# Slices between the loads of x, and the scatters of the fills behind the clearing of borders and rows

### What does this kernel compute?

```python
x = _layernorm(x + gnn0(x, edges, W1, b1, W2, b2))            # 4 layers: x = relu((x + sum of sources) @ W1 + b1) @ W2 + b2
x = _layernorm(x + gnn1(x, edges, edge_type_8, W, root, bias))    # mean over each of 8 relations
x = _layernorm(x + gnn2(x, edges, edge_type_16, weight, comp, ...))
x = _layernorm(x + gnn3(x, edges, edge_type_8, W, gates, ...))
# in gnn2: 16 relation matrices mixed from 8 bases
w_rel = (comp @ weight.reshape(B, D_NODE * D_OUT)).reshape(R, D_NODE, D_OUT)
```

### What was edited?

The slices 0 to 3 are asked for between the loads of x; the later slices keep their order, but other ones fall to each layer, so that the last three follow the third search at once. The scatters of moved edges come behind all slices. The borders and the last rows are cleared next, and only then come the 44 scatters of the fills, the second half of them waiting for the first. In the last turn of the last pass one gather of the second group counts on a semaphore of its own, so that TensorE's first group waits for that tile alone.

```diff
-EARLY_SLICES = (range(0, 4), range(4, 7), range(7, 16), ())
+EARLY_SLICES = (range(4, 9), range(9, 12), range(12, 16), ())
...
+            hold(sp, peak_set, 1)
+            peak_sp = load_peak(mybir.EngineType.SP)
+            sp.sem_inc(slice_out, 1)
             sp.wait_ge(flushed, WINDOWS + FBANKS)
...
+            def basis(z):
+
+                sp.wait_ge(slice_step, z * SLOPS + 1)
+                sp.dma_start(sl_in, g2w[:, :, z * SL:(z + 1) * SL].rearrange("b d o -> d b o")).then_inc(basis_in, 16)
+
+            def mixed(z):
+
+                sp.wait_ge(slice_step, (z + 1) * SLOPS + 1)
+                sp.dma_start(wrel[:, :, z * SL:(z + 1) * SL].rearrange("r d o -> d r o"), sl_out).then_inc(slice_out, 16)
...
-                        if z == 2 and not general:
+                        if z == 6 and not general:
...
             with sp.Else():
+                x_chunk(2)
+                x_chunk(3)
+                basis(0)
+                for c in range(4, CH - 1):
+                    x_chunk(c)
+                    mixed(c - 4)
+                    basis(c - 3)
+                mixed(CH - 5)
+                basis(CH - 4)
+                last_x_chunk()
+                sp.wait_ge(xt_ps, CH - 1)
+                matrices(0)
+                mixed(CH - 4)
...
-                                                ).then_inc(msgs_in[third_of(ph, u)][c], 16)
+                                                ).then_inc(msgs_in[third_of(ph, u)][2 if ph == 3 and u.last() and c == 1 and j == 0 else c], 16)
...
+            def last_rows_cleared():
+                pool.wait_ge(low_free, 2)
+                nc.gpsimd.memset(xn[:, BLOCKS - 1, :], 0.0).then_inc(xpad_set, 1)
...
-                slices(0, 2)
+                slices(0, 6)
                 pool.wait_ge(late_counted, LISTS_SET)
...
+                slices(6, 7)
                 pool.wait_ge(ends_in, ENDS_IN + NONE_OUT)
                 pool.dma_start(firsts_b, first_list.partition_broadcast(P)).then_inc(edges_in, 16)
-                slices(2, 4)
+                slices(7, 9)
                 pool.wait_ge(late_counted, NODES_SET)
                 found_rows(lambda b: sixteen[:, b, :], lambda b: eighths, row_i)
-                slices(4, 7)
+                slices(9, 12)
                 pool.wait_ge(late_counted, EIGHTS_SET)
                 found_rows(lambda b: eight[:, b, :], lambda b: dst[0:E // 8 * 8].rearrange("(r e) -> r e", e=8), row_i)
-                for n in range(SWAPPED // 4):
-                    edges_part(n)
-                slices(7, 9)
+                slices(12, 13)
                 pool.wait_ge(late_counted, HOLES_SET)
                 pool.wait_ge(loops_in, (LISTED + 2 * LN) * 16)
                 found_rows(lambda b: found[:, b:b + 1], lambda b: edge_codes, row_i)
+                slices(13, 16)
+                for n in range(SWAPPED // 4):
+                    edges_part(n)
+                pads()
+                last_rows_cleared()
                 pool.wait_ge(loops_in, (LISTED + 3 * LN) * 16)
-                filled(0)
-                slices(9, 16)
-                pads()
+                holes_filled(0)
+                codes_filled(0)
                 pool.wait_ge(edges_out, (SWAPPED + KINDS_OF_LIST) * 16)
                 pool.wait_ge(loops_in, (LISTED + 3 * LN + KINDS_OF_LIST) * 16)
-                filled(1)
+                holes_filled(1)
+                codes_filled(1)
                 passes(False)
```

More of the change, by code:

```diff
@@ L790, in _, with x_chunk @@
             sp.dma_start(b2c, g0b2.rearrange("l d -> d l")).then_inc(bias_in, 16)
+            hold(sp, peak_set, 1)
+            peak_sp = load_peak(mybir.EngineType.SP)
+            sp.sem_inc(slice_out, 1)
             sp.wait_ge(flushed, WINDOWS + FBANKS)
-            for c in range(2, CH - 1):
+            def x_chunk(c):
                 if c >= 4:
@@ L796, in _, with last_x_chunk @@
                 sp.dma_start(unc[:, c % 2, :, :], x[c * KB:(c + 1) * KB].rearrange("(b p) f -> p b f", p=P)).then_inc(xc_in[c % 2], 16)
[L797 to L801, removed]
+            def last_x_chunk():
+                sp.wait_ge(xpad_set, 1)
+                sp.dma_start(unc[0:LASTN, (CH - 1) % 2, 0, :], x[(BLOCKS - 1) * P:N]).then_inc(xc_in[(CH - 1) % 2], 16)
+            def basis(z):
[4 more added lines that the diff above has]
+                sp.dma_start(wrel[:, :, z * SL:(z + 1) * SL].rearrange("r d o -> d r o"), sl_out).then_inc(slice_out, 16)
             def matrices(l):
@@ L817, in layers @@
                                 sp.dma_start(by_place(holes[g]), no_hole.bitcast(I32).rearrange("p (h i) -> p h i", h=LISTS)).then_inc(ends_in, 16)
[L818 to L821, removed]
+                        basis(z)
+                        mixed(z)
                     if l < LAYERS - 2:
@@ L828, in layers @@
                         sp.dma_start(wrow, g0b2[l + 1:l + 2].rearrange("l d -> (l d)").partition_broadcast(P)).then_inc(wmat_in, 16)
-            sp.wait_ge(xt_ps, CH - 1)
-            matrices(0)
             with sp.If(peak_sp > 0):
+                for c in range(2, CH - 1):
+                    x_chunk(c)
+                last_x_chunk()
+                sp.wait_ge(xt_ps, CH - 1)
+                matrices(0)
                 layers(True)
@@ L1177, in passes @@
                     pads()
-                pool.wait_ge(low_free, 2)
-                nc.gpsimd.memset(xn[:, BLOCKS - 1, :], 0.0).then_inc(xpad_set, 1)
+                    last_rows_cleared()
                 for ph, table, idx, weight in ((1, table1, idx8, w1), (2, table2, tile16, w2), (3, table3, idx8, None)):
@@ L1217, in emptied_tile, with holes_filled, codes_filled @@
                     return (LB + b) * TPT + EMPTY_AT
-                def filled(h):
-                    of_half = [(h * KINDS_OF_LIST + g, g) for g in range(KINDS_OF_LIST)]
-                    for b, g in of_half:
+                def holes_filled(h):
+                    for g in range(KINDS_OF_LIST):
+                        b = h * KINDS_OF_LIST + g
                         pool.indirect_dma_start(holes[g], bass.IndirectOffsetOnAxis(ap=slot_c[:, b:b + 1], axis=0), pairs[:, b, :].bitcast(I32), None
                                                 ).then_inc(edges_out, 16)
-                    for b, g in of_half:
+                def codes_filled(h):
+                    for g in range(KINDS_OF_LIST):
+                        b = h * KINDS_OF_LIST + g
                         pool.indirect_dma_start(loop_codes[g], bass.IndirectOffsetOnAxis(ap=node_i[:, b:b + 1], axis=0), found[:, b:b + 1], None
                                                 ).then_inc(loops_in, 16)
-                slices(0, 2)
+                slices(0, 6)
                 pool.wait_ge(late_counted, LISTS_SET)
@@ L1716, in sums @@
                             landed(t, 0)
-                        landed(t, 1)
+                        if t.last():
+                            pe.wait_ge(msgs_in[third_of(ph, t)][2], msgs_upto(ph, t, 2) - 16 * SIZES[2] + 16)
+                        else:
+                            landed(t, 1)
                     elif c == 1:
-                        if not t.last():
+                        if t.last():
+                            pe.wait_ge(msgs_in[third_of(ph, t)][1], msgs_upto(ph, t, 1) - 16)
+                        else:
                             landed(t, 2)
```

### What does the profiler show before the change?

How to read it: one execution, slowest core, us unless ns; L and a number is a source line. 1 busy time by engine, 2 the same in 40 slices (tenths; PEclk the granted TensorE clock), 3 DMA queues, 4 the chain that set the end, 5 groups by cost and what they waited for, 6 DMA issues and landing times.

```text
span 2306.2 us, 32953 instructions
## 1 busy us (share of the span) xinstructions
PE 1442.8 (63%) x7450; PEld 963.7 (42%) x7451; DVE 1130.3 (49%) x2967; ACT 594.9 (26%) x1667; POOL 1440.0 (62%) x1645
## 2 busy tenths in 40 slices
PE   3776989998918677777787645554545443334343
PEld 2332444544404556566665434333333333233232
DVE  7888123312137476667667666555555422222222
ACT  1776000000000333333333245444444100000000
POOL 6000047776470577777777677777777777777775
PEclk7888999999959888988889867667666665655656
DMA  1000031000315533333333322222222222222221
GB/s 34 0 0 10 13 24 11 8 4 2 6 22 51 121 92 111 110 94 111 111 110 93 111 61 80 80 78 79 79 80 80 72 57 55 56 56 56 56 56 46
DMA packets 144797, 137.09 MB, mean 59 GB/s; under 512 B 98987, under 2 KB 116501, under 8 KB 141563
## 3 DMA queue, kind: packets, MB, share of 16 engines
q0 software_dynamic: 43264, 79.81, 13.5%
q1 hardware_dynamic: 101435, 56.15, 10.2%
HBM read 90.44 MB, written 45.45 MB: 59 GB/s over the span
## 4 chain that ended last, share of the span: by engine, by line
POOL 47%; issue 18%; PE 15%; ACT 5%; DMA 5%; DVE 4%; another core or an unknown queue 3%; ACTq 1%; POOLq 1%; SPq 0%; DVEq 0%
POOL adj L1113 42%; PE acc L1456 9%; ACT adj L1857 4%; PE acc L1729 3%; DMA adj<-table,adj 2%; DMA node_rep<-in_L_gnn_weight_dram 2%; POOL node_rep L1059 1%; POOL edges L1070 1%; POOL node_rep L1063 1%; POOL gw L1214 1%; PE acc L1343 1%; ACTq L1850 1%; DVE adj L2801 0%; ACT adj L1916 0%
## 5 line engine op out<-in xcount | busy, mean ns | idle before, releaser
L1113 POOL DMA_INDIRECT adj<-table,adj x788 | 750.8, 953 | 244.2 <-issue 232.8
L1729 PE MATMUL acc<-adj 128*128 x1672 | 324.7, 367 | 392.2 <-DMA adj<-table,adj 206.5
L1113 POOL DMA_INDIRECT adj<-tablex,adj x416 | 395.5, 951 | 200.3 <-issue 126.5
L1729 PEld LDWEIGHTS acc<-adj 128*128 128x128 f32 x1672 | 293.7, 269 | 445.8 <-issue 445.4
L1456 PE MATMUL acc<-adj,feat 128*128 (+1 forms) x2100 | 417.5, 360 | 24.6 <-issue 24.4
L1916 ACT ACTIVATE adj<-adj 128x128 f32<-128x128 f32 x810 | 258.0, 391 | 440.0 <-DMA adj<-tablex,adj 271.6
L1654 PE MATMUL acc<-adj 128*128 128x128 f32 x1664 | 246.3, 311 | 103.1 <-ACT adj L1916 80.4
L2146 DVE TENSOR_TENSOR adj<-acc,drel 128x768 f32<-128x768 f32 (+1 forms) x148 | 139.7, 946 | 334.1 <-PE acc L1729 333.6
L1654 PEld LDWEIGHTS acc<-adj 128*128 128x128 f32 x1664 | 231.9, 222 | 141.8 <-issue 141.6
L1456 PEld LDWEIGHTS acc<-adj,feat 128*128 (+1 forms) x2100 | 188.6, 99 | 241.7 <-issue 43.6
L1059 POOL TENSOR_TENSOR node_rep<-node_rep,compb 128x128 f32<-128x128 f32 x128 | 55.8, 436 | 326.6 <-DMA node_rep<-in_L_gnn_weight_dram 317.7
(11 more groups left out here) (437 smaller groups left out, 1616.7 us busy)
## 6 DMA issues: line engine op xcount, KB each, us to landing
table<-adj SPq DMA_DIRECT2D x24, 1024.0 KB, 4.1
table<-adj SPq DMA_DIRECT2D x25, 512.0 KB, 2.8
adj<-table,adj POOLq DMA_INDIRECT x790, 2.5
adj<-tablex,adj POOLq DMA_INDIRECT x416, 2.6
table<-adj SPq DMA_DIRECT2D x25, 64.0 KB
out_dram<-adj SPq DMA_DIRECT2D x24, 64.0 KB, 1.6
temp<-in_x_dram SPq DMA_DIRECT2D x4, 256.0 KB, 3.1
wrel<-node_rep SPq DMA_DIRECT2D x16, 64.0 KB
```

What stands on the lines that cost most here:

```text
L1113: pool.indirect_dma_start(ring[:, p_, 0:D], None, rows_, bass.IndirectOffsetOnAxis(ap=gidx[:, p_:p_ + 1], axis=0)).then_inc(msgs_in[third_ ...
L1729: last = nc.tensor.matmul(acc[:, bass.ds(blk[s], width)], hot[:, c, j, :], ring_flat[:, bass.ds(place[s], width)], start=False, stop=True, ...
```

### How fast was the old version?

| what | value |
|---|---|
| median of 3 runs | 2307.55 us (2303.91 to 2308.65) |
| the profiled execution's own time | 2307.87 us |
| span of the profile | 2306.2 us |
| mean granted clock of TensorE | 0.78 |
| PE busy | 1442.8 us (63%) |
| DVE busy | 1130.3 us (49%) |
| ACT busy | 594.9 us (26%) |
| POOL busy | 1440.0 us (62%) |
| chain that ended last: POOL | 47% of the span |
| chain: issue, PE | 18%, 15% |

### What was predicted before the run?

The prediction took TensorE's dense layers as the bound where the change acts, with the passes afterwards following GpSimd's gathers. It summed 2307.5 - 49 (TensorE's wait) - 1 (split semaphore) = 2257 us, range 2247 to 2281.

### Faster or slower?

Faster: a run takes 2.2% less time than it did.

| | before | changed |
|---|---|---|
| median | 2308.1 us (2303.91 to 2309.36) | 2256.51 us (2254.08 to 2258.71) |
| span of the profile | 2306.2 us | 2257.0 us |

The ratio is 0.9779, with a 95% interval of 0.9762 to 0.9797: 2.2% faster, some 51 us. The page of the changed kernel has one instruction more (32954 and 32953) and nearly the same busy times; only the span is clearly shorter.

The account below looks back on a forecast made before the run.

Parts of the forecast that it names:

- The wait of TensorE would shrink from 52.8 to about 4 us: TensorE's wait before the four transposes in its last dense layer: some 4 us instead of 52.8, 49 us off the path.
- The transposes would come near 635 us: TensorE's four transposes in the last dense layer: from 684.10 to near 635, 26.8 us after a clearing near 609.
- The scatters would be over before the first gather and delay nothing in the likeliest case: GpSimd's 44 scatters after the clearing: from near 620 to near 690; slowed loads or table writes would mean 2257 to 2280.
- The first gather would come near 717 us: GpSimd's first gather, behind the scatters of the fills: moves from 766.30 to about 717 us.
- The end of the last pass would give 1 us: Last turn of the last pass: the split semaphore may give 1 us.
- The time would be on the other side if the slices held up the loads of x or the searches: VectorE enters the second layer late, TensorE starves there, scatters precede the first gather: about 2315 us; chance of slower 0.04.

### Why the forecast held, and which of its steps did not

The main cause: GpSimd clears the borders of the adjacency 68 us earlier (589.06 instead of 657.26 us), because it mixes four slices in time that it had spent idle, and because the first 22 scatters of the fills, with the 27.27 us that a slice waited behind them, no longer stand ahead of the clearing. So the edge weights are ready when TensorE gets to their transposes, and the 52.76 us for which TensorE stood still in the last layer are gone. The measured 2256.5 us against 2308.1 before is that gain and 15 us more ahead of it, less 22 us that were lost behind it, and some 3 us at the end of the last pass.

- *The wait of TensorE would shrink from 52.8 to about 4 us.* The mechanism held, and the wait is gone altogether; GpSimd came to the borders at 557.2 us, where 560 was forecast. Each of its two causes alone takes most of the wait away: with the slices left late and only the scatters moved, the kernel took 2272.7 us (ratio 0.9831) and TensorE waited 15.8 us; with the early slices and the first half of the fills left ahead of the last slices it took 2266.5 us (ratio 0.9815) and TensorE waited 6.4 us. The gains of 1.7% and 1.9% make only 2.2% together. With both causes gone GpSimd waits for TensorE instead (31.82 us ahead of the clearing), and the last store of the table is held up by the second half's scatters (24.29 us), which it did not do with the first half left ahead (3.55 us).
- *The transposes would come near 635 us.* They came at 616.3. This step failed: the sum left out that the first 22 scatters also held up TensorE in the layers themselves. From the same point of the second-to-last layer to the same point of the last it took 42.8 us before and 30.2 us after; for 8.75 us of the difference TensorE stood still, and the rest was a granted clock of 0.88 instead of 1.00. With the first half of the fills put back ahead of the last slices the timeline again showed 12.7 us without work there, and in the old order with the codes of the fills (4 bytes each, the second 11 scatters of either half) written 256 bytes apart the same way took 30.2 us. The low part of the adjacency was also free earlier than a third into TensorE's stretch: GpSimd cleared it 8.5 us after that stretch began, not 13.6.
- *The scatters would be over before the first gather and delay nothing in the likeliest case.* This step failed too. The range named it as a risk, but the sum left only some 6 us for the wait between the halves (690 - 620 less two halves of 32 us) and nothing for the table's store. GpSimd waited 32.13 us between the two halves of the scatters; they were over near 690 all the same, at 694.5 us, as they had begun 19 us earlier than forecast. What lay on the chain was the last store of the table, which came behind the second half's codes and took 24.29 us instead of 3.56 us, and two times that TensorE stood still during GpSimd's wait (4.61 and 5.29 us). With the codes written 256 bytes apart, and the order of the work the same, GpSimd's wait fell to 1.90 us and the store to 3.56 us, TensorE no longer stood still there, and the kernel took 2230.1 us (ratio 0.964): the slow landing costs the changed kernel 1.4%, which is 32 us by the ratios and 28 us by the first gathers of the two traces.
- *The first gather would come near 717 us.* It came at 720.8, but that was luck: two errors cancel, with the transposes 19 us earlier than forecast and the way from them to the gather 22 us longer than before. So it is luck too that the total, 2256.5 us, comes this close to the forecast of 2257.
- *The end of the last pass would give 1 us.* It gave 2 to 3: with one gather on a semaphore of its own, 8 matmuls instead of 16 follow the last gather, and 10.9 us instead of 14.1 us lie between its start and the end of the span (11.2 to 11.8 us in three other runs with the same split).
- *The time would be on the other side if the slices held up the loads of x or the searches.* Nothing of that happened: the first slice began at 226 us instead of 308, and TensorE reached the same point of the second-to-last layer 2.3 us earlier than before (550.31 against 552.59).

The slow landing was in the trace of the kernel before: a slice waited 27.27 us for a load that took under 4 us elsewhere. It was read mainly as a cost of the place where the scatters stood, but it went with them. In the old order of the work, spreading the codes alone took 1.5% off the kernel before (2276.6 us, ratio 0.9849).

The Trainium skill, "DMA: Bandwidth & Descriptors", section Specifications, says that transfers under 512 bytes are done as a read, a change and a write. No run here shows whether that was done. The runs show that size alone did not decide: the codes were 4 bytes each in both runs, and GpSimd waited 32.13 us for them in neighbouring words and 1.90 us with the words 256 bytes apart. What in the memory makes neighbouring words slow was not measured.

### What carries over to other kernels?

In this kernel the wait behind a row of small scatters belonged to the scatters: moving them moved it from a slice's load (27.27 us) to the table's store (24.29 us). So look at what comes next, and price that before you count a gain. If scatters write neighbouring words, try spreading them first; here it took 1.4% and 1.5% off the two orders of the same work. And two causes that hold up the same step are worth, together, only what that step has to give until the next wait takes over: the change without its early slices gave 1.7%, without the move of the first 22 scatters 1.9%, and with both 2.2%.

### What did the runs show of the hardware that was not expected?

- Eleven scatters of 128 codes each, to 128 different neighbouring words of 4 bytes, had landed only 32 us after the last one was issued. During that wait the engines of the DMA were hardly busy: from 633 to 665 us they moved 33 packets. With the words 256 bytes apart the wait was 1.90 us.
- TensorE stood still twice in that time (4.61 and 5.29 us, "issue"), and neither stall came with the codes apart. The only packet recorded from 648 to 666 us, around the two stalls, was one of the instruction queue, near 650 us and so ahead of the first of them:

```profile
q8 instruction: 1, 0.02, 1.2%
```

That TensorE waited for its own instructions fits this, but it was not shown. The Trainium skill, "Runtime: NRT & Kernel Launch", section Instruction fetch mechanics, says that an engine's sequencer fetches its next block of instructions through a DMA queue of its own while the present one runs, and that the cost is mostly hidden; if the stalls are such fetches, they were not hidden here.
